# Wide GpSimd operations in a state scan: four channel tiles per instruction, two groups in the ring

## The chip, the cores and the metric

The kernel runs on one core of one Trainium2 chip. The metric is the device time of one launch in microseconds, the median of the runs. A core has five engines with instruction streams of their own: TensorE (PE in the profile) multiplies matrices into PSUM, VectorE (DVE) and GpSimd (POOL) do elementwise work, ScalarE (ACT) does functions and copies, and SyncE (SP) issues the DMAs. The engines meet only through semaphores.

## The reference

Per batch element (4 of them, 512 tokens, width 512) the reference runs two residual blocks of two parts each: a quantised linear pair and a routed gelu feed-forward network; then a state scan (Mamba style) and a mixture of low-rank maps. The change touches the scan alone, cut here to its core:

```python
A = -jnp.exp(A_log)                                  # [512 channels, 16 states]
def step(state, xs):
    d_t, B_t, C_t, u_t = xs
    dA = jnp.exp(d_t[..., None] * A)
    state = state * dA + (d_t * u_t)[..., None] * B_t[:, None, :]
    y_t = jnp.einsum('ben,bn->be', state, C_t)       # sum over the 16 states
    return (state, y_t)
y = y + D[None, :, None] * u
y = y * jax.nn.silu(z)
```

The input of the scan is the context tensor, which does not depend on the first block, so a scan can be worked on while the same batch's first block runs.

## The kernel before

Channels lie on the 128 partitions, in four tiles `e` (T = 4); time (512 steps) lies along the free axis. One scan **slot** is one pair of state index `n` and channel tile `e`, 128x512 elements; there are SLOTS = 64 of them in a batch, numbered `i = 4 n + e`. For each slot

- ScalarE computes the decay `dA = exp(delta * A)` into one of two PSUM buffers (`decay`, L573);
- GpSimd computes the **product** `ring[i % 8] = du[e] * Bs[n % 2]` (`dbu`, L427), three slots ahead of the scan (AHEAD = 3);
- VectorE **scans** it in place, `state = state * dA + product` (L1143), and **multiplies** the slot before it by C, which TensorE has broadcast to all partitions in PSUM (`cmul`, L1137);
- GpSimd **adds** the result to `y[e]` (`add_up`, L452).

The ring holds RING = 8 slots. The product of slot `i` waits for the add of slot `i - 8`; the scan waits for the product of its own slot; the add waits for the multiplication of its slot; the multiplication of slot `i - 1` is issued behind the scan of slot `i`. B is copied from PSUM to `Bs` (two buffers) by ScalarE (`evac_b`, L568), which waits until the products that read the old contents are done. All waits count semaphores: `dbu` and `ysum` rise by one per GpSimd instruction.

The order of the work is written out by hand. ORDER (L68 to L102) lists for each engine its stages in the order of issue, and `walk` (L314) issues them: the first batch's early stages, then a hardware loop over batches in which the late stages of the batch before (LATE, and the scan slots from SCAN_TAIL = 53 on) stand among the early stages of the present one, then the last batch's late stages. So scan slots stand between all other work. On VectorE the stages that the steps of the prediction name are: `gateup` and `silu` (L1241, L1243, after slots 3 and 4), `quant2` (smoothed, scales with L1208, then `clipped` with L1218, between slots 9 and 13), `down`, `mixed` and the statistics of layer norm f (L1066 to L1079, ahead of slot 17), its residual add L1269 (after slot 21), `x_keep` (four times L1281, after slot 44), `route0`, and, across the loop's edge, the statistics of q and z (after slots 55 and 57). Ahead of the scan stand `smooth1` with the diagonal L1189, `y_gate` (L1101), `y_add`, `ln_x` and `quant1`. On GpSimd small roots for the layer norms (L408, L410) and for the smoothing (L416) stand between the slots. L1101, L1189, L1241, L1243, L1269 and L1281 read two operands from SBUF; L1143, L1137, L1235, L1289, L1322 and L1327 read one from PSUM.

Two other users of the ring's memory: slots 6 and 7 hold the diagonal `dg1` until TensorE has read it (`smooth1_p`), and ScalarE's softplus uses all of it ahead of the first product.

Of the kernel before, what the change touches and what calls it, by code (L numbers as in the profile page):

```python
# [23 lines left out]
P = 128  # L24
B, L, DM = 4, 512, 512
DC = 256
F1 = 2048
NS, TAPS, DR = 16, 4, 16
KX, RX = 8, 64
T = L // P  # L30
# [4 lines left out]
SLOTS = NS * T  # L35
RING = 8
AHEAD = 3
BANKS = 2
B_CAST = (-6, -5)
C_CAST = 1  # L40
GROUPS = FK // 2
SCAN_TAIL = 53
LN_EPS = 1e-5
# [13 lines left out]
ALU = mybir.AluOpType  # L57
# [4 lines left out]
def pieces(*runs):  # L62

    return [(stage, k) for stage, first, n in runs for k in range(first, first + n)]
# [4 lines left out]
    "sp": pieces(("load", 0, 3), ("load_w", 0, 2), ("load_w2", 0, 1), ("store", 0, 1)),  # L69
    "pool": pieces(("scan", 53, 9), ("ln_q", 0, 1), ("gate_z", 0, 1), ("scan", 62, 2), ("scan_end", 0, 1), ("soft", 0, 1),  # L70
        ("gate_z", 1, 1), ("smooth1", 0, 1), ("weights", 0, 1), ("scan_go", 0, 1), ("ln_x", 0, 1), ("scan", 0, 6), ("smooth2", 0, 1),
        ("scan", 6, 11), ("ln_f", 0, 1), ("scan", 17, 36)),
    "act": pieces(("gelu1", 0, 4), ("scan", 53, 2), ("gelu1", 4, 2), ("scan", 55, 2), ("gelu1", 6, 1), ("scan", 57, 3), ("gelu1", 7, 1),
# [34 lines left out]

def is_late(stage, k):
    return stage in LATE or (stage == "scan" and k >= SCAN_TAIL)  # L110

# [17 lines left out]
def released(use, i):  # L129
# [13 lines left out]
FIRST, LOOP, LAST = range(3)  # L143
# [10 lines left out]
       "x_proj_p": 1, "x_proj_a": 1, "x_proj_v": 6, "dt_proj_p": T, "dt_proj_a": 2 * T + 3, "soft_v": 1, "soft_g": 2 * T,  # L154
       "evB": NS, "castB": NS, "castC": NS, "exp": SLOTS, "scan": SLOTS, "cmul": SLOTS, "dbu": SLOTS, "ysum": SLOTS,
       "y_gate_v": 2, "y_add_p": T, "y_add_v": T, "y_init": T,
# [10 lines left out]
def build(nc, x, fside, ctx_in, r_w, r_b, w1, b1, w2, b2, in_w, conv_w, conv_b, xp_w, dt_w, dt_b, a_log, d_skip,  # L167
          U, V, W1, bh, W2, bk, out):
    with ExitStack() as stack:
# [66 lines left out]
        du = sb("du", [P, T, L])  # L236
        y = sb("y", [P, T, L])
# [57 lines left out]
        def after(eng, what, b, k):  # L295

            n = b * PER[what] + k
            if not isinstance(n, int) or n > 0:
                eng.wait_ge(sems[what], n)
# [14 lines left out]
        def walk(name, eng, stages):  # L314

            for s, k in ORDER[name]:
                if not is_late(s, k):
                    stages[s](0, FIRST, k)
            with eng.Fori(1, B) as b:
                for s, k in ORDER[name]:  # L320
                    if s in ONCE:
                        continue
                    stages[s](b - 1 if is_late(s, k) else b, LOOP, k)
            for s, k in ORDER[name]:
                if is_late(s, k):
                    stages[s](B - 1, LAST, k)
# [59 lines left out]
        def _(pool):  # L386
# [31 lines left out]

            def dbu(b, i):
                n, e = divmod(i, T)  # L420
                if n == 0:
                    after(pool, "du_g", b, e + 1)
                after(pool, "evB", b, n + 1)
                after(pool, "ysum", b, i - RING + 1)
                if i == RING - 2:
                    after(pool, "smooth1_p", b, 2)
                nc.gpsimd.tensor_tensor(ring[:, i % RING, :], du[:, e, :], Bs[:, n % 2, :], ALU.mult).then_inc(sems["dbu"], 1)  # L427

# [14 lines left out]

            def add_up(b, i):

                n, e = divmod(i, T)
                after(pool, "cmul", b, i + 1)
                if i == 0:
                    after(pool, "y_init", b, T)
                if n:  # L450
                    after(pool, "ysum", b, i - T + 1)
                nc.gpsimd.tensor_tensor(y[:, e, :], y[:, e, :], ring[:, i % RING, :], ALU.add).then_inc(sems["ysum"], 1)  # L452

            def scan(b, when, i):
                if i + AHEAD < SLOTS:
                    dbu(b, i + AHEAD)
                if i:
                    add_up(b, i - 1)

            def scan_end(b, when, piece):  # L460
                add_up(b, SLOTS - 1)

# [13 lines left out]
        def _(act):  # L476
# [86 lines left out]
            def evac_b(b, n):  # L563
                after(act, "castB", b, n + 1)
                if n < 2:
                    after(act, "cmax1_p", b, n + 1)
                after(act, "dbu", b, (n - 1) * T)
                nc.scalar.activation(Bs[:, n % 2, :], bcB[:], ACT.Copy).then_inc(sems["evB"], 1)  # L568
# [418 lines left out]
        def _(dve):  # L987
# [109 lines left out]
            def y_gate(b, when, h):  # L1097
                lo, hi = h * T // 2, (h + 1) * T // 2
                after(dve, "gate_z_a", b, hi)
                after(dve, "ysum", b, SLOTS)  # L1100
                nc.vector.tensor_tensor(y[:, lo:hi, :], y[:, lo:hi, :], hb[:, lo:hi, :], ALU.mult).then_inc(sems["y_gate_v"], 1)  # L1101
# [37 lines left out]
            def scan(b, when, i):  # L1139
                after(dve, "exp", b, i + 1)  # L1140
                after(dve, "dbu", b, i + 1)
                r = ring[:, i % RING, :]
                nc.vector.tensor_tensor_scan(r, dA[:, i % 2, :], r, 0.0, ALU.mult, ALU.add).then_inc(sems["scan"], 1)  # L1143
                if i:
                    cmul(b, i - 1)
# [219 lines left out]
```

## Time and profile before

| | |
|---|---|
| median of 3 runs | 1261.03 us (1260.99 to 1262.66) |
| span of the profiled execution | 1263.9 us |
| mean granted TensorE clock | 0.818 of full speed |
| VectorE busy | 937.1 us (74%), 1148 instructions |
| TensorE busy | 906.3 us (72%), 3956 matmuls |
| GpSimd busy | 779.0 us (62%), 625 instructions |
| ScalarE busy | 644.4 us (51%), 922 instructions |
| GpSimd's adds (L452) | 256, 340.9 us |
| GpSimd's products (L427) | 256, 344.5 us |
| VectorE's scans (L1143) | 256, 310.9 us |
| VectorE's multiplications by C (L1137) | 256, 169.1 us |

A busy share is an average over stages with different limits, and no engine is near 100%. What sets the time is read from the waits and the timelines, stage by stage. In the rows below a timeline line gives the start and the duration in microseconds, engine, line, operation, the tiles written and read with their shapes, the count of merged instructions, and in brackets the idle time before it with its releaser. A batch lasts about 288 us; batch 1, the first that runs wholly in the loop, is the one read here (its scan runs from 395 to 597 us).

### The profile page before, as it was taken

How to read it: one execution, taken by the hardware profiler on the slowest of the kernel's cores; microseconds unless marked ns; L12 is line 12 of the kernel's file. 1: busy time of each engine (PE TensorE's matmuls, PEld its weight loads, DVE VectorE, ACT ScalarE, POOL GpSimd, SP SyncE). 2: the span in 40 equal slices, each digit the busy share in tenths (PEclk: the TensorE clock that was granted, in tenths of full speed). 3: DMA queues.
4: the chain of work that ended last, by engine and by line, in shares of the span. 5: the costliest groups of instructions: out<-in, count | busy, mean ns of one | idle time of the engine just before them, and what ended most of it. 6: DMA issues, size and time to landing. Idle time of an engine off the chain costs nothing.

```text
span 1263.9 us, 13340 instructions
## 1 busy us (share of the span) xinstructions
PE 906.3 (72%) x3956; PEld 502.4 (40%) x3956; DVE 937.1 (74%) x1148; ACT 644.4 (51%) x922; POOL 779.0 (62%) x625
## 2 busy tenths in 40 slices
PE   4423247797948488987858588988857588889588
PEld 2212126363325235554334235554234335555243
DVE  4789998869387988678387998678487998687311
ACT  2566346645726345836726345837626345847120
POOL 0158789976162779987171779987171779997000
PEclk9656558898788578988887678989887678999779
DMA  7303000000000002210100001310000000300000
GB/s 214 133 1 133 0 17 1 4 30 1 34 0 1 1 1 92 92 37 1 34 0 1 1 1 62 122 37 1 7 27 1 1 1 35 133 1 1 1 0 34
DMA packets 25806, 40.80 MB, mean 32 GB/s; under 512 B 7076, under 2 KB 9672, under 8 KB 25208
## 3 DMA queue, kind: packets, MB, share of 16 engines
q1 hardware_dynamic: 25720, 39.80, 9.0%
q8 instruction: 36, 0.59, 0.2%
q14 instruction: 50, 0.41, 0.1%
HBM read 35.60 MB, written 4.19 MB: 31 GB/s over the span
## 4 chain that ended last, share of the span: by engine, by line
PE 30%; DVE 21%; issue 19%; POOL 14%; ACT 12%; SPq 2%; DMA 1%; POOLq 0%; DVEq 0%; ACTq 0%
PE main L922 8%; PE main L740 8%; DVE ring L1143 6%; POOL ring L427 5%; POOL y L452 4%; PE main L975 3%; PE main L688 3%; DVE ring L1137 2%; PE main L756 2%; ACT fq L672 2%; POOL ring L434 1%; PE main L763 1%; PE main L770 1%; ACT L672 1%; ACT L573 1%
## 5 line engine op out<-in xcount | busy, mean ns | idle before, releaser
L452 POOL TENSOR_TENSOR y<-y,ring 128x512 f32<-128x512 f32 x256 | 340.9, 1333 | 165.2 <-ACT y L561 87.9
L1143 DVE TENSOR_TENSOR_SCAN ring<-dA,ring 128x512 f32<-128x512 f32 x256 | 310.9, 1216 | 60.5 <-ACT dA L573 55.9
L427 POOL TENSOR_TENSOR ring<-du,Bs 128x512 f32<-128x512 f32 x256 | 344.5, 1348 | 1.0 <-ACT Bs L568 1.0
L573 ACT ACTIVATE dA<-delta,A_c 128x512 f32<-128x512 f32 x256 | 174.1, 689 | 199.8 <-DVE ring L1143 198.9
L922 PE MATMUL main<-late,fq 128*128 128x512 f32 x512 | 234.1, 616 | 0.7 <-ACT fq L672 0.7
L1137 DVE TENSOR_TENSOR ring<-ring,bcC 128x512 f32<-128x512 f32 x256 | 169.1, 662 | 41.6 <-PE bcC L790 41.6
L740 PE MATMUL main<-hb,w_hl 128*128 128x256 f16 x1536 | 182.8, 280 | 18.4 <-ACT fq L672 9.3
L740 PEld LDWEIGHTS main<-hb,w_hl 128*128 128x128 f16 x1536 | 152.9, 101 | 51.0 <-ACT fq L672 12.4
L922 PEld LDWEIGHTS main<-late,fq 128*128 128x128 f32 x512 | 100.4, 198 | 126.8 <-issue 124.7
L434 POOL TENSOR_TENSOR ring<-ring,du 128x512 f32<-128x512 f32 x16 | 23.3, 1456 | 121.0 <-ACT ring L552 121.0
L790 PE MATMUL bcC<-bc,pick 96*128 96x512 bf16 x64 | 28.4, 444 | 63.4 <-DVE ring L1137 63.4
L672 ACT ACTIVATE fq<-main,vecs,down_by 128x256 f32<-128x256 f32 x128 | 63.2, 562 | 16.5 <-PE main L740 16.1
L975 PE MATMUL main<-UT,late 128*128 128x512 f32 x128 | 63.6, 647 | 2.1 <-DVE x L1327 1.2
L740 PE MATMUL main<-late,V_hl 128*128 128x512 f16 x192 | 58.2, 467 | 0.0
L740 PE MATMUL main<-late,W_hl 128*128 128x512 f16 x192 | 51.8, 436 | 4.4 <-DVE late L1055 4.4
L573 ACT ACT_TABLE_LOAD x40 | 51.3, 1283 | 0.7
L688 PE MATMUL main<-ident,xn 128*128 128x128 f32 x128 | 23.6, 344 | 37.9 <-DVE xn L1218 25.8
L672 ACT ACT_TABLE_LOAD x36 | 46.2, 1283 | 5.1 <-issue 4.5
L756 PE MATMUL main<-Bs,in_T 128*128 128x512 f32 x64 | 40.7, 783 | 10.3 <-DVE delta L1094 5.3
L568 ACT ACTIVATE Bs<-bcB 128x512 f32<-128x512 f32 x64 | 37.1, 580 | 17.5 <-PE bcB L776 17.5
L776 PE MATMUL bcB<-bc,pick 96*128 96x512 bf16 x64 | 29.2, 456 | 20.1 <-ACT Bs L568 20.1
L1094 DVE SCALAR_TENSOR_TENSOR delta<-main,conv_c,delta 128x511 f32<-128x511 f32 (+2 forms) x48 | 35.5, 748 | 7.9 <-ACT delta L521 6.6
(230 smaller groups left out, 1330.3 us busy)
## 6 DMA issues: line engine op xcount, KB each, us to landing
late<-in_L_ffn_w_dram SPq DMA_DIRECT2D x5, 4096.0 KB, 15.1
xc<-in_x_dram SPq DMA_DIRECT2D x4, 1024.0 KB, 5.1
fq<-in_fside_BxS2xS_dram SPq DMA_DIRECT2D x4, 1024.0 KB, 5.3
out_dram<-x SPq DMA_DIRECT2D x4, 1024.0 KB, 11.7
c_sb<-in_ctx_dram SPq DMA_DIRECT2D x4, 512.0 KB, 9.9
late<-in_L_ffn_V_dram SPq DMA_DIRECT2D x1, 1024.0 KB, 13.5
late<-in_L_ffn_U_dram SPq DMA_DIRECT2D x8, 128.0 KB, 4.9
y<-in_L_ffn_W_dram SPq DMA_DIRECT2D x1, 1024.0 KB, 6.5
```

The costliest lines, as they stand in the source:

```text
L427: nc.gpsimd.tensor_tensor(ring[:, i % RING, :], du[:, e, :], Bs[:, n % 2, :], ALU.mult).then_inc(sems["dbu"], 1)
L452: nc.gpsimd.tensor_tensor(y[:, e, :], y[:, e, :], ring[:, i % RING, :], ALU.add).then_inc(sems["ysum"], 1)
L568: nc.scalar.activation(Bs[:, n % 2, :], bcB[:], ACT.Copy).then_inc(sems["evB"], 1)
L573: nc.scalar.activation(dA[:, i % 2, :], delta[:, e, :], ACT.Exp, scale=A_c[:, e, n:n + 1]).then_inc(sems["exp"], 1)
L672: nc.scalar.activation(gT[:, f, :], src, ACT.Gelu_apprx_tanh, bias=b1_c[:, f:f + 1], scale=down_by[:, 0:1]).then_inc(sems[f"up{h}_a"], 1)
L688: return nc.tensor.transpose(dst, src, ident[0:src.shape[0], 0:src.shape[0]])
L740: m = nc.tensor.matmul(bank, left(a, k), right(c, k), start=(k == 0 and n == 0), stop=(k == DK - 1 and n == 2))
L756: m = nc.tensor.matmul(bank, in_T[:, k, e * P:(e + 1) * P], ctxT[:, k, :], start=(k == 0), stop=(k == CK - 1))
L922: m = nc.tensor.matmul(bank, gT[:, f, i * P:(i + 1) * P], w2_sb[:, f, :], start=(f == 0), stop=(f == FK - 1))
L975: m = nc.tensor.matmul(bank, xnd[:, j, i * P:(i + 1) * P], UT[:, j, :], start=(j == 0), stop=(j == T - 1))
L1137: nc.vector.tensor_tensor(r, r, bcC[:], ALU.mult).then_inc(sems["cmul"], 1)
L1143: nc.vector.tensor_tensor_scan(r, dA[:, i % 2, :], r, 0.0, ALU.mult, ALU.add).then_inc(sems["scan"], 1)
```

## The change

GpSimd's product and add each take all four channel tiles of one state index in one instruction of 128x2048 elements; `Bs` is broadcast over the four tiles. The ring keeps its 8 slots and now holds two groups of four. AHEAD is one group. The add of a group waits for the multiplications of all four of its slots, the product of a group waits for the add of the group two before it, and in `scan` the add of group `g - 1` is issued ahead of the product of group `g + 1` (before, the product came first). VectorE's scan waits for the product of its group. GpSimd's places in ORDER are renumbered in groups, and its part of a scan that falls into the next iteration starts at group 13; ScalarE's, TensorE's and VectorE's orders stay as they were, as does everything that these engines compute.

```diff
-AHEAD = 3
+WIDE = 4
+WIDES = SLOTS // WIDE
+RING_WIDES = RING // WIDE
+AHEAD = 1
...
-SCAN_TAIL = 53
+SCAN_TAIL = {"pool": 13, "act": 53, "pe": 53, "dve": 53}
...
-    "pool": pieces(("scan", 53, 9), ("ln_q", 0, 1), ("gate_z", 0, 1), ("scan", 62, 2), ("scan_end", 0, 1), ("soft", 0, 1),
-        ("gate_z", 1, 1), ("smooth1", 0, 1), ("weights", 0, 1), ("scan_go", 0, 1), ("ln_x", 0, 1), ("scan", 0, 6), ("smooth2", 0, 1),
-        ("scan", 6, 11), ("ln_f", 0, 1), ("scan", 17, 36)),
+    "pool": pieces(("scan", 13, 2), ("ln_q", 0, 1), ("gate_z", 0, 1), ("scan", 15, 1), ("scan_end", 0, 1), ("soft", 0, 1),
+        ("gate_z", 1, 1), ("smooth1", 0, 1), ("weights", 0, 1), ("scan_go", 0, 1), ("ln_x", 0, 1), ("scan", 0, 2), ("smooth2", 0, 1),
+        ("scan", 2, 2), ("ln_f", 0, 1), ("scan", 4, 9)),
...
-            def dbu(b, i):
-                n, e = divmod(i, T)
+            def dbu(b, g):
+                n, e = divmod(g * WIDE, T)
+                at = g % RING_WIDES * WIDE
                 if n == 0:
-                    after(pool, "du_g", b, e + 1)
+                    after(pool, "du_g", b, e + WIDE)
                 after(pool, "evB", b, n + 1)
-                after(pool, "ysum", b, i - RING + 1)
-                if i == RING - 2:
+                after(pool, "ysum", b, g - RING_WIDES + 1)
+                if g == RING_WIDES - 1:
                     after(pool, "smooth1_p", b, 2)
-                nc.gpsimd.tensor_tensor(ring[:, i % RING, :], du[:, e, :], Bs[:, n % 2, :], ALU.mult).then_inc(sems["dbu"], 1)
+                nc.gpsimd.tensor_tensor(ring[:, at:at + WIDE, :], du[:, e:e + WIDE, :],
+                                        Bs[:, n % 2, :].unsqueeze(1).broadcast_to([P, WIDE, L]), ALU.mult).then_inc(sems["dbu"], 1)
...
-            def add_up(b, i):
-
-                n, e = divmod(i, T)
-                after(pool, "cmul", b, i + 1)
-                if i == 0:
+            def add_up(b, g):
+
+                e = g * WIDE % T
+                at = g % RING_WIDES * WIDE
+                after(pool, "cmul", b, (g + 1) * WIDE)
+                if g == 0:
                     after(pool, "y_init", b, T)
-                if n:
-                    after(pool, "ysum", b, i - T + 1)
-                nc.gpsimd.tensor_tensor(y[:, e, :], y[:, e, :], ring[:, i % RING, :], ALU.add).then_inc(sems["ysum"], 1)
-
-            def scan(b, when, i):
-                if i + AHEAD < SLOTS:
-                    dbu(b, i + AHEAD)
-                if i:
-                    add_up(b, i - 1)
+                if g * WIDE >= T:
+                    after(pool, "ysum", b, g - T // WIDE + 1)
+                nc.gpsimd.tensor_tensor(y[:, e:e + WIDE, :], y[:, e:e + WIDE, :], ring[:, at:at + WIDE, :], ALU.add).then_inc(sems["ysum"], 1)
+
+            def scan(b, when, g):
+                if g:
+                    add_up(b, g - 1)
+                if g + AHEAD < WIDES:
+                    dbu(b, g + AHEAD)
...
                 after(dve, "exp", b, i + 1)
-                after(dve, "dbu", b, i + 1)
+                after(dve, "dbu", b, i // WIDE + 1)
```

The last pair of lines is taken from VectorE's `scan`. In the same way ScalarE's wait ahead of copying B, and `y_gate`'s wait for the last add, now count groups.

## Rows read from the trace of the kernel before

**Rows 1.** VectorE by line: operation, count | busy us, mean ns | idle, releasers

```profile
L1143 DVE TENSOR_TENSOR_SCAN ring<-dA,ring 128x512 f32<-128x512 f32 x256 | 310.9, 1216 | 60.5 <-ACT dA L573 55.9 <-POOL ring L427 2.8 <-issue 1.7
```

**Rows 2.** timeline of all engines, 567 to 569 us: start, duration, engine, line, operation

```profile
567.23 0.69 DVE L1137 TENSOR_TENSOR ring<-ring,bcC 128x512 f32<-128x512 f32 x1 [6.88 <-PE bcC L790]
...
568.00 1.26 POOL L452 TENSOR_TENSOR y<-y,ring 128x512 f32<-128x512 f32 x1 [3.31 <-DVE ring L1137]
```

**Rows 3.** GpSimd's groups by line, columns as in rows 1

```profile
L410 POOL TENSOR_TENSOR nmr_x<-mean_x,rs_x 128x4 f32<-128x4 f32 x4 | 0.8, 202 | 0.3
```

**Rows 4.** timeline of GpSimd, the split of the weights, 92 to 102 us

```profile
92.06 6.13 POOL L467 TENSOR_TENSOR w_hl<-late,w_hl 128x2048 f16<-128x2048 f32 x1
...
98.16 4.05 POOL L467 TENSOR_TENSOR w_hl<-late,w_hl 128x2048 f16<-128x2048 f32 x1
```

**Rows 5.** timeline of GpSimd, three adds in a row

```profile
307.38 3.72 POOL L452 TENSOR_TENSOR y<-y,ring 128x512 f32<-128x512 f32 x3
```

**Rows 6.** timeline of VectorE, 88 to 103 us

```profile
88.10 6.16 DVE L1048 SCALAR_TENSOR_TENSOR V_hl<-x,up_by,V_hl 128x2048 f16<-128x2048 f32 x1
...
98.81 3.43 DVE L1208 TENSOR_SCALAR sc<-rm 128x8 f32<-128x8 f32 x1
```

**Rows 7.** timeline of VectorE around slots 20 and 21, 470 to 476 us

```profile
470.21 1.21 DVE L1143 TENSOR_TENSOR_SCAN ring<-dA,ring 128x512 f32<-128x512 f32 x1
...
473.63 2.29 DVE L1269 TENSOR_TENSOR xc<-xc,xn 128x2048 f32<-128x2048 f32 x1
```

**Rows 8.** timeline of all engines, head of batch 1, 361 to 367 us

```profile
361.50 5.68 POOL L427 TENSOR_TENSOR ring<-du,Bs 128x512 f32<-128x512 f32 x3 [0.32 <-ACT Bs L568]
...
361.72 2.12 DVE L1189 TENSOR_TENSOR ring<-ident,sv 128x1024 f32<-128x1024 f32 x1
...
363.77 2.28 DVE L1101 TENSOR_TENSOR y<-y,hb 128x1024 f32<-128x1024 f32 x1
```

**Rows 9.** timeline of VectorE, slot 3's multiplication and silu, 406 to 412 us

```profile
406.68 0.66 DVE L1137 TENSOR_TENSOR ring<-ring,bcC 128x512 f32<-128x512 f32 x1
...
407.61 1.61 DVE L1241 SCALAR_TENSOR_TENSOR xn<-xn,hb 128x1024 f32<-128x1024 f32 x1 [0.27 <-ACT xn L640]
...
409.26 2.17 DVE L1243 SCALAR_TENSOR_TENSOR hb<-xn,hb 128x1024 f32<-128x1024 f32 x1
```

**Rows 10.** timeline of VectorE, smooth2 to the clip of c_sb, 421 to 444 us

```profile
421.99 1.22 DVE L1183 TENSOR_SCALAR sv<-sq 128x2 f32<-128x2 f32 x1 [0.82 <-POOL sq L416]
...
427.72 0.66 DVE L1137 TENSOR_TENSOR ring<-ring,bcC 128x512 f32<-128x512 f32 x1
...
434.89 0.17 DVE L1208 TENSOR_SCALAR sc<-rm 128x8 f32<-128x8 f32 x1
...
441.75 0.66 DVE L1137 TENSOR_TENSOR ring<-ring,bcC 128x512 f32<-128x512 f32 x1
...
442.99 0.68 DVE L1218 TENSOR_SCALAR c_sb<-c_sb 128x1024 f32<-128x1024 f32 x1
```

**Rows 11.** timeline of GpSimd behind the root of layer norm f

```profile
464.84 1.27 POOL L427 TENSOR_TENSOR ring<-du,Bs 128x512 f32<-128x512 f32 x1
```

**Rows 12.** timeline of VectorE, slots 27 to 36, 495 to 515 us

```profile
495.68 0.66 DVE L1137 TENSOR_TENSOR ring<-ring,bcC 128x512 f32<-128x512 f32 x1
...
503.58 1.22 DVE L1143 TENSOR_TENSOR_SCAN ring<-dA,ring 128x512 f32<-128x512 f32 x1
...
513.42 1.22 DVE L1143 TENSOR_TENSOR_SCAN ring<-dA,ring 128x512 f32<-128x512 f32 x1 [2.91 <-ACT dA L573]
```

**Rows 13.** timeline of VectorE, x_keep, 537 to 544 us

```profile
537.22 6.04 DVE L1281 SCALAR_TENSOR_TENSOR x<-b_bc,sig,xc 128x512 f32<-128x512 f32 x4
```

**Rows 14.** timeline of VectorE, statistics of q and z, 576 to 585 us

```profile
576.00 0.93 DVE L1072 TENSOR_SCALAR mean_q<-st_q 128x4 f32<-128x4 f32 x1
...
578.68 0.66 DVE L1137 TENSOR_TENSOR ring<-ring,bcC 128x512 f32<-128x512 f32 x1
...
583.16 1.23 DVE L1074 SCALAR_TENSOR_TENSOR ve_z<-st_z 128x2 f32<-128x2 f32 x1
```

More of the change, by code:

```diff
@@ L106, with is_late @@
 ONCE = {"weights", "load_w"}
-def is_late(stage, k):
-    return stage in LATE or (stage == "scan" and k >= SCAN_TAIL)
+def is_late(name, stage, k):
+    return stage in LATE or (stage == "scan" and k >= SCAN_TAIL[name])
 TAKES = {"ctx_t": [CK], "in_proj": [1] * T, "x_proj": [1], "y_add": [T], "dt_proj": [T], "cmax1": [1, 1], "xt_x": [T], "smooth1": [2], "hid": [1] * DK,
@@ L154 @@
        "x_proj_p": 1, "x_proj_a": 1, "x_proj_v": 6, "dt_proj_p": T, "dt_proj_a": 2 * T + 3, "soft_v": 1, "soft_g": 2 * T,
-       "evB": NS, "castB": NS, "castC": NS, "exp": SLOTS, "scan": SLOTS, "cmul": SLOTS, "dbu": SLOTS, "ysum": SLOTS,
+       "evB": NS, "castB": NS, "castC": NS, "exp": SLOTS, "scan": SLOTS, "cmul": SLOTS, "dbu": WIDES, "ysum": WIDES,
        "y_gate_v": 2, "y_add_p": T, "y_add_v": T, "y_init": T,
@@ L316, in walk @@
             for s, k in ORDER[name]:
-                if not is_late(s, k):
+                if not is_late(name, s, k):
                     stages[s](0, FIRST, k)
@@ L322, in walk @@
                         continue
-                    stages[s](b - 1 if is_late(s, k) else b, LOOP, k)
+                    stages[s](b - 1 if is_late(name, s, k) else b, LOOP, k)
             for s, k in ORDER[name]:
-                if is_late(s, k):
+                if is_late(name, s, k):
                     stages[s](B - 1, LAST, k)
@@ L442, in scan_go @@
                     dbu(b, i)
-            def add_up(b, i):
-                n, e = divmod(i, T)
-                after(pool, "cmul", b, i + 1)
-                if i == 0:
-                    after(pool, "y_init", b, T)
-                if n:
-                    after(pool, "ysum", b, i - T + 1)
-                nc.gpsimd.tensor_tensor(y[:, e, :], y[:, e, :], ring[:, i % RING, :], ALU.add).then_inc(sems["ysum"], 1)
-            def scan(b, when, i):
-                if i + AHEAD < SLOTS:
-                    dbu(b, i + AHEAD)
-                if i:
-                    add_up(b, i - 1)
+            def add_up(b, g):
[3 more added lines that the diff above has]
+                if g == 0:
+                    after(pool, "y_init", b, T)
+                if g * WIDE >= T:
[6 more added lines that the diff above has]
+                    dbu(b, g + AHEAD)
             def scan_end(b, when, piece):
-                add_up(b, SLOTS - 1)
+                add_up(b, WIDES - 1)
             def weights(b, when, piece):
@@ L566, in evac_b @@
                     after(act, "cmax1_p", b, n + 1)
-                after(act, "dbu", b, (n - 1) * T)
+                after(act, "dbu", b, (n - 1) * T // WIDE)
                 nc.scalar.activation(Bs[:, n % 2, :], bcB[:], ACT.Copy).then_inc(sems["evB"], 1)
@@ L1099, in y_gate @@
                 after(dve, "gate_z_a", b, hi)
-                after(dve, "ysum", b, SLOTS)
+                after(dve, "ysum", b, WIDES)
                 nc.vector.tensor_tensor(y[:, lo:hi, :], y[:, lo:hi, :], hb[:, lo:hi, :], ALU.mult).then_inc(sems["y_gate_v"], 1)
```

## The prediction, made from the kernel before alone

> **What bounds the kernel now.** The table of busy shares comes first: no engine is full and VectorE is the fullest, so the bound is a chain between engines. Next I read what VectorE waited for ahead of its scans (the grouped view): 55.9 us for ScalarE's decay, and only 2.8 us in 256 scans for GpSimd's product [rows 1]. So GpSimd is not late today. The ring lets it run three slots ahead of the scan and fall up to five behind, and this slack hides its work. Last I read the timelines of VectorE and GpSimd side by side through batch 1 (360 to 597 us of the span): VectorE runs nearly without a gap through that stretch, so whatever stalls it there moves everything behind it, unless a wait on another engine is long enough to swallow the stall. The end of a batch has such a wait: 6.88 us for the broadcast of C ahead of slot 52's multiplication [rows 2]. The question is therefore where VectorE will stand still in the new order.
>
> **One wide instruction on GpSimd.** A 4-element operation takes 0.20 us [rows 3] and a 512-element one 1.26 us [rows 2]: 2.09 ns for each further element, hence 0.20 + 2044 x 2.09 ns = 4.47 us for 2048 elements, my value W. No such instruction is in the trace. Its ends: 4.05 us, the undisturbed 2048-element split of the weights, which has f16 operands [rows 4]; and 4.96 us, four times the 1.24 us at which three narrow ones follow each other [rows 5]. I take 4.47 because it comes from f32 operations of the same lines. The Trainium skill (GPSIMD Engine Reference, section 3.1, Elementwise: side-by-side cycle accounting) gives 4497 ns for an f32 add of this size; with that in place of W the sum below would be 2 us larger. A hand-off over a semaphore costs 0.08 us (the multiplication ends at 567.92, the add starts at 568.00) [rows 2].
>
> **What VectorE and GpSimd do to each other.** At 88.10 VectorE begins a 2048-element operation with two operands in SBUF and needs 6.16 us; GpSimd begins its next split at 92.06 and needs 6.13 instead of 4.05. VectorE waited for the split in progress to finish, then GpSimd waited for VectorE. At 98.81 a tiny VectorE operation on 8 elements lasts 3.43 us, until 102.24, which is where the split begun at 98.16 ends (102.21) [rows 4, 6]. So such an operation waits for the whole GpSimd instruction in progress, and what it loses grows with that instruction's length. The scan and the multiplication by C read one operand from PSUM and are not hit; the operations on small statistics, clips and gates between them are. The Trainium skill states the rule that speaks against this change (Advanced Engine Details and Errata, section VectorE Performance Modes): VectorE's second SBUF port is shared with GpSimd, so instructions that need it block each other. The trace agrees [rows 4, 6]; without it the sum would be that of rival 1.
>
> **The new order.** The add of group g-1 now waits for the multiplication of its last slot, which VectorE does after the first scan of group g. Behind it on GpSimd is the product of group g+1, which also waits for that add, since the ring holds two groups; and VectorE's first scan of group g+1 waits for that product. From the end of that multiplication to that scan there now lie at least R = 2 W + 3 x 0.08 = 9.18 us. The wide instructions also stand in the way of the operations above. Batch 1, step by step (own time of a two-operand VectorE operation: 2.29 us for 2048 elements [rows 7], so 1.1 for 1024 and 0.57 for 512):
>
> 1. Head of the batch. The first product starts at 361.50 and ends at 365.97; the diagonal (L1189) and the gate (L1101) wait for it and end at 365.97 + 2.2 = 368.17 instead of 366.05 [rows 8]: **+2.1**. The chain from the gate over y_add to the next layer norm moves with it.
> 2. Silu. Slot 3's multiplication ends at 407.34, add 0 starts 0.08 later, before L1241 (407.61). L1241 waits for the add, the product of group 2 waits for L1241, L1243 waits for that product: 407.42 + 4.47 + 1.1 + 4.47 + 1.1 = 418.56 instead of 411.43 [rows 9]: **+7.1**.
> 3. Quant2, scales. Slot 7's multiplication ends at 428.38; add 1 and the next product hold the port until 437.48; L1208 wants it at 434.89 [rows 10]: **+2.6**.
> 4. Quant2, clip. Slot 11's multiplication ends at 442.41; add 2 runs to 446.96; the clip of c_sb, begun at 442.99, ends near 447.6 instead of 443.67 [rows 10]: **+3.9**.
> 5. Layer norm f. Its root now stands ahead of add 3 and the product of group 5. Both start where the first narrow product starts today, at 464.84, and end at 473.94; slot 20 is scanned at 470.21 [rows 7, 11]: **+3.7**.
> 6. L1269. Slot 20's scan is followed by slot 19's multiplication, which ends about 1.8 us after the scan began (1.21 and 0.66, slightly overlapped) [rows 7, 9]; add 4 holds the port to 476.55, then L1269 runs to 478.84 instead of 475.92 [rows 7]: **+2.9**.
> 7. Too little between two groups. From the end of slot 27's multiplication (496.34) to slot 32's scan are 7.24 us today; from slot 31's (1.8 after 503.58, so near 505.4) to slot 36's scan 8.05 [rows 12]. R asks for 9.18: **+1.9 and +1.1**.
> 8. The four operations of x_keep, 537.22 to 543.26 [rows 13]. The first passes, then add, second, product, third and fourth: 0.57 + 4.47 + 0.57 + 4.47 + 1.14 = 11.2 us instead of 6.04: **+5.2**.
> 9. Tail, statistics of z. Slot 55's multiplication ends at 579.34; add 13 and the product of group 15 hold the port until 588.44, and L1074 ends there instead of at 584.39 [rows 14]: **+4.1**.
> 10. Given back: four small waits for narrow instructions vanish, as GpSimd is then idle; the first is L1183 (1.22, with 0.17 undisturbed), the last L1072 of the q statistics (0.93) [rows 10, 14]. Together about **-3.5**.
>
> Free of cost: slot 52's scan comes 2.8 us late, under the 6.88 us wait [rows 2]; the last add, 3.2 us longer, ends some 50 us ahead of the gate that reads it [rows 5, 8]; the roots for smooth2 and the q norm come no later, since GpSimd has then nothing in front of them but finished work.
>
> Sum: 2.1 + 7.1 + 2.6 + 3.9 + 3.7 + 2.9 + 3.0 + 5.2 + 4.1 - 3.5 = 31.1 us a batch. The same lines recur in all four batches, so 4 x 31.1 = 124 us; the first batch is ordered a little differently at its head and I cost it the same. Added to the profiled span, 1263.9 + 124 = 1388; the median of the runs lies 2.9 us below that span, so the forecast is **1385 us**. W enters 17 times in a batch: 0.42 less gives 7.1 a batch less (1357), 0.49 more gives 8.3 a batch more (1418).
>
> **The rivals.**
> *Rival 1, the ring alone:* VectorE gets its turn inside a wide instruction as it does today. Then only the two-group ring costs: steps 5 and 7: 6.7 a batch, 27 in all, **1288**. Against it: V_hl and L1208 waited to the end of a 2048-element instruction [rows 4, 6]. For it: only two such cases.
> *Rival 2, hidden anyway:* waits of VectorE on TensorE and ScalarE swallow the stalls, **1261**. For it speaks 6.88 us in one place [rows 2]; against it, that VectorE's own late output is what TensorE and ScalarE wait for in steps 1 to 5, so their work moves along.
> *Rival 3, faster:* one long turn in place of four short ones. Steps 2 and 8 lose 1.7 and 3.8 us to narrow instructions today, step 1 about 2, step 10 gives back 3.5. If the wide pair always ended ahead of VectorE's next two-operand operation, 11 a batch would go: 1261 - 44 = **1217**. It decides if such an operation stands over 9 us behind the multiplication that starts the add; in steps 2 to 6 it stands 0.3 to 6.5 us behind.
> *Rival 4, the wide form is no cheaper or dearer:* four rows cost 4.96 us or more, for the broadcast of B is not in the trace in this form: **1418 and up**.
>
> **How the numbers follow.** Forecast with its bounds (1357 to 1418) 0.72; rival 1, or something between it and the forecast (1285 to 1357) 0.14; rival 2, 0.03; rival 3, 0.04; above 1418, 0.07. The range 1305 to 1420 leaves out rivals 2 and 3, the lower half of rival 1's share and most of the upper tail, 0.2 together. A difference of 0.2% (2.5 us) is about what a measurement of this kernel can tell from no change. Faster: rival 3 with half of rival 2's scatter, 0.05; same 0.02; slower 0.93.
>
> **What would show it.** GpSimd's two lines with 64 instructions each and means of 4.5 us or somewhat more (some wait for VectorE). L1243 near 5.5 us instead of 2.17, the clip of c_sb near 4.6, L1269 near 5.2, two of the x_keep operations near 5 us. VectorE's idle time before its scan, charged to the product, of about 7 us a batch instead of 2.8 in the whole run. A batch of about 319 us between the same scans. The forecast is wrong if L1243 stays near 2 us (rival 1), if VectorE's waits on TensorE shrink by what its stalls grow (rival 2), or if the wide instruction is far from 4.5 us.

## The result: 1396.8 us instead of 1261.3, and the profile after

The changed kernel takes **1396.76 us** (1394.16 to 1397.89), the kernel before beside it 1261.26: a ratio of 1.106, 95% interval 1.104 to 1.108. The profiled execution spans 1394.7 us at a mean granted clock of 0.786; before, 1263.9 and 0.818. In the changed file the line numbers are shifted: the product stands at L431 (L427), the add at L458 (L452), the multiplication by C at L1143 (L1137), the scan at L1149 (L1143), and VectorE's other lines six further on.

The grouped view first (operation, shapes, count | busy us, mean ns | idle before, releasers), after:

```profile
L431 POOL TENSOR_TENSOR ring<-du,Bs 128x2048 f32<-128x2048 f32 x64 | 302.9, 4733 | 8.7 <-ACT Bs L574 0.9
L458 POOL TENSOR_TENSOR y<-y,ring 128x2048 f32<-128x2048 f32 x64 | 292.2, 4565 | 301.6 <-DVE ring L1143 301.6
...
L1149 DVE TENSOR_TENSOR_SCAN ring<-dA,ring 128x512 f32<-128x512 f32 x256 | 311.1, 1217 | 119.7 <-POOL ring L431 77.7 <-ACT dA L579 38.5 <-issue 3.2
L1143 DVE TENSOR_TENSOR ring<-ring,bcC 128x512 f32<-128x512 f32 x256 | 169.0, 662 | 15.2 <-PE bcC L796 15.0
...
L1287 DVE SCALAR_TENSOR_TENSOR x<-b_bc,sig,xc 128x512 f32<-128x512 f32 x16 | 45.0, 2870 | 0.0
...
L1249 DVE SCALAR_TENSOR_TENSOR hb<-xn,hb 128x1024 f32<-128x1024 f32 x4 | 21.6, 5399 | 0.1
```

The change did to GpSimd what it says: its product and add fall from 685 us to 302.9 + 292.2 = 595. GpSimd was not the bound, and 90 us less of its work buys nothing. The scan's own time is the same, its idle time doubles, from 60.5 to 119.7 [rows 1], and VectorE becomes **busier** with the same 1148 instructions: 1026.5 us instead of 937.1. Of the 130.8 us of longer span, 89.4 are instructions of VectorE that last longer because they stand still in the middle, and 41.4 are idle time.

The timeline of batch 1 shows both kinds (start, duration, engine, line, operation, count, idle before it; VectorE and GpSimd side by side, at the end a row of TensorE):

```profile
436.38 4.51 POOL L458 TENSOR_TENSOR y<-y,ring 128x2048 f32<-128x2048 f32 x1 [27.57 <-DVE ring L1143]
436.48 5.49 DVE L1247 SCALAR_TENSOR_TENSOR xn<-xn,hb 128x1024 f32<-128x1024 f32 x1 [0.18 <-ACT xn L646]
441.04 5.29 POOL L431 TENSOR_TENSOR ring<-du,Bs 128x2048 f32<-128x2048 f32 x1
442.01 5.40 DVE L1249 SCALAR_TENSOR_TENSOR hb<-xn,hb 128x1024 f32<-128x1024 f32 x1
...
468.94 2.77 DVE L1214 TENSOR_SCALAR sc<-rm 128x8 f32<-128x8 f32 x1
...
478.82 4.55 DVE L1224 TENSOR_SCALAR c_sb<-c_sb 128x1024 f32<-128x1024 f32 x1
...
505.38 4.53 POOL L458 TENSOR_TENSOR y<-y,ring 128x2048 f32<-128x2048 f32 x1
510.05 4.53 POOL L431 TENSOR_TENSOR ring<-du,Bs 128x2048 f32<-128x2048 f32 x1
514.61 1.22 DVE L1149 TENSOR_TENSOR_SCAN ring<-dA,ring 128x512 f32<-128x512 f32 x1 [3.47 <-POOL ring L431]
518.04 5.11 DVE L1275 TENSOR_TENSOR xc<-xc,xn 128x2048 f32<-128x2048 f32 x1
...
553.27 1.22 DVE L1149 TENSOR_TENSOR_SCAN ring<-dA,ring 128x512 f32<-128x512 f32 x1 [3.31 <-POOL ring L431]
...
588.29 11.24 DVE L1287 SCALAR_TENSOR_TENSOR x<-b_bc,sig,xc 128x512 f32<-128x512 f32 x4
...
639.42 4.40 DVE L1082 SCALAR_TENSOR_TENSOR mean_z<-st_z,mean_z 128x2 f32<-128x2 f32 x1
...
666.70 5.33 PE L769 MATMUL main<-u,xp_T 128*48 128x512 f32 x8 [2.81 <-ACT u L533]
```

Add, L1247, product and L1249 take turns, one whole instruction at a time: L1247 ends 1.08 us behind the add (441.97 against 440.89), the product 4.36 us behind L1247, L1249 1.08 us behind the product. So L1249 needs 5.40 us where it needed 2.17 [rows 9]. The clip of c_sb (4.55, before 0.68 [rows 10]), L1275 (5.11, before 2.29 [rows 7]), x_keep (11.24, before 6.04 [rows 13]) and a z statistic of two elements (4.40) tell the same. At 514.61 and 553.27 the scan itself waits, for the product that stands behind the last add: the ring.

### The profile page after: what moved, and what is told of

Its sections match the earlier page's. It is cut to its first block, busy times and chain, and to the rows that moved or that the text cites. A ratio compares the mean times of both kernels' runs of the same rounds, so it can differ in the third digit from the quotient of the medians.

```text
span 1394.7 us, 12462 instructions
## 1 busy us (share of the span) xinstructions
PE 919.0 (66%) x3948; PEld 511.8 (37%) x3956; DVE 1026.5 (74%) x1148; ACT 645.2 (46%) x922; POOL 707.9 (51%) x241
## 4 chain that ended last, share of the span: by engine, by line
issue 27%; DVE 25%; POOL 20%; PE 18%; ACT 9%; DMA 1%; SPq 0%; DVEq 0%; POOLq 0%; ACTq 0%
POOL y L458 10%; PE main L746 6%; POOL ring L431 5%; DVE ring L1149 5%; DVE ring L1143 3%; DVE x L1287 3%; PE main L694 2%; PE main L762 2%; PE main L928 2%; PE main L769 1%; POOL ring L439 1%; DVE delta L1100 1%; DVE rm L1209 1%; PE main L776 1%; POOL delta L441 1%
## 5 line engine op out<-in xcount | busy, mean ns | idle before, releaser
L458 POOL TENSOR_TENSOR y<-y,ring 128x2048 f32<-128x2048 f32 x64 | 292.2, 4565 | 301.6 <-DVE ring L1143 301.6
L1149 DVE TENSOR_TENSOR_SCAN ring<-dA,ring 128x512 f32<-128x512 f32 x256 | 311.1, 1217 | 119.7 <-POOL ring L431 77.7
L431 POOL TENSOR_TENSOR ring<-du,Bs 128x2048 f32<-128x2048 f32 x64 | 302.9, 4733 | 8.7 <-ACT Bs L574 0.9
L746 PE MATMUL main<-hb,w_hl 128*128 128x256 f16 x1536 | 191.5, 289 | 10.9 <-issue 5.7
L1143 DVE TENSOR_TENSOR ring<-ring,bcC 128x512 f32<-128x512 f32 x256 | 169.0, 662 | 15.2 <-PE bcC L796 15.0
L746 PEld LDWEIGHTS main<-hb,w_hl 128*128 128x128 f16 x1536 | 158.4, 104 | 50.1 <-issue 11.7
L796 PE MATMUL bcC<-bc,pick 96*128 96x512 bf16 x64 | 31.4, 490 | 125.3 <-DVE ring L1143 125.1
L678 ACT ACTIVATE fq<-main,vecs,down_by 128x256 f32<-128x256 f32 x128 | 63.4, 563 | 15.2 <-PE main L746 14.8
L981 PE MATMUL main<-UT,late 128*128 128x512 f32 x128 | 59.5, 612 | 2.1 <-DVE x L1333 1.2
L796 PEld LDWEIGHTS bcC<-bc,pick 96*128 96x128 bf16 x64 | 6.7, 105 | 147.2 <-DVE ring L1143 144.6
L746 PE MATMUL main<-late,W_hl 128*128 128x512 f16 x192 | 48.2, 414 | 4.5 <-DVE late L1061 4.5
L694 PE MATMUL main<-ident,fq 128*128 128x128 f32 x80 | 15.2, 343 | 49.6 <-DVE fq L1255 45.4
```

The lines of the kernel that those rows point to most:

```text
L431: nc.gpsimd.tensor_tensor(ring[:, at:at + WIDE, :], du[:, e:e + WIDE, :], Bs[:, n % 2, :].unsqueeze(1).broadcast_to([P, WIDE, L]), ALU.mul ...
L458: nc.gpsimd.tensor_tensor(y[:, e:e + WIDE, :], y[:, e:e + WIDE, :], ring[:, at:at + WIDE, :], ALU.add).then_inc(sems["ysum"], 1)
L678: nc.scalar.activation(gT[:, f, :], src, ACT.Gelu_apprx_tanh, bias=b1_c[:, f:f + 1], scale=down_by[:, 0:1]).then_inc(sems[f"up{h}_a"], 1)
L694: return nc.tensor.transpose(dst, src, ident[0:src.shape[0], 0:src.shape[0]])
L746: m = nc.tensor.matmul(bank, left(a, k), right(c, k), start=(k == 0 and n == 0), stop=(k == DK - 1 and n == 2))
L981: m = nc.tensor.matmul(bank, xnd[:, j, i * P:(i + 1) * P], UT[:, j, :], start=(j == 0), stop=(j == T - 1))
```

## The experiments

The theory: the loss has two parts. The **port** (a VectorE operation with two operands in SBUF, a clip or a small statistic waits for a whole GpSimd instruction, and these are now four times as long; so the two engines do not meet through semaphores alone) and the **ring** (two groups leave at least two wide instructions between the end of a group's multiplications and the scan of the next but one). Rivals hold one of the two for the whole. All times below are medians, each with a ratio to the kernel before on the same chip and its 95% interval. The diffs are cut to their core; in each kernel the lines shift by a few.

**1. The wide instructions issued as four narrow ones**, everything else as changed (two groups, waits by group, order):

```diff
-                nc.gpsimd.tensor_tensor(ring[:, at:at + WIDE, :], du[:, e:e + WIDE, :],
-                                        Bs[:, n % 2, :].unsqueeze(1).broadcast_to([P, WIDE, L]), ALU.mult).then_inc(sems["dbu"], 1)
+                for k in range(WIDE):
+                    nc.gpsimd.tensor_tensor(ring[:, at + k, :], du[:, e + k, :], Bs[:, n % 2, :], ALU.mult).then_inc(sems["dbu"], 1)
...
+                for k in range(WIDE):
+                    nc.gpsimd.tensor_tensor(y[:, e + k, :], y[:, e + k, :], ring[:, at + k, :], ALU.add).then_inc(sems["ysum"], 1)
```

> The changed kernel's order, its two-group ring and its waits for whole groups, but each wide instruction is issued as four of 512 elements again. Theory 1 (port and ring): VectorE waits for one narrow instruction only, so the stalls of steps 1 to 4, 6, 8 and 9 fall to what they were before; what stays is the ring: between two groups 8 narrow instructions at 1.24 us, about 10.1 us, which costs about 4.5 at the layer norm f and 8 in five gaps, 12.5 us a batch, so about 1311 us (1295 to 1330). Theory 2 (the two-group ring and its order alone cost the 135 us): nothing is won, 1397 us or more, since four narrow instructions are no shorter than a wide one.

Measured 1349.03 us, ratio 1.068 (1.065 to 1.070); between the theories. The grouped view of this kernel:

```profile
L1150 DVE TENSOR_TENSOR_SCAN ring<-dA,ring 128x512 f32<-128x512 f32 x256 | 311.1, 1217 | 164.2 <-POOL ring L432 133.6 <-ACT dA L580 27.5 <-issue 2.8
L1288 DVE SCALAR_TENSOR_TENSOR x<-b_bc,sig,xc 128x512 f32<-128x512 f32 x16 | 23.1, 1500 | 0.0
...
L1250 DVE SCALAR_TENSOR_TENSOR hb<-xn,hb 128x1024 f32<-128x1024 f32 x4 | 8.7, 2170 | 0.1
```

The port's part is gone: the silu line is back at 2170 ns, x_keep at 1500, and VectorE's busy time at 935.2 us. What stays is idle time in front of the scan, 133.6 us for the product. So the two-group ring, filled by narrow instructions, costs far more by itself than I had put it at: slots 13 to 16 +3.6, 17 to 20 +4.7 and 24 to 44 +8.0, some 16 us in batch 1. With four narrow instructions the hand-over is longer (4 x 1.24 = 4.96 for one group instead of 4.5, more where VectorE cuts in). And the product of group 4 is late here; in the wide kernel it ends 0.66 us ahead of slot 16's scan, as a clip that stalled for 3.9 us has held that scan up. No run has the two-group ring alone with wide instructions.

**2. A third group in the ring**, wide instructions kept (the third group lies on the memory of `u`, free by then), and the product of group g+1 issued ahead of the add of group g-1:

```diff
-RING = 8
+RING = 12
...
             def scan(b, when, g):
-                if g:
-                    add_up(b, g - 1)
                 if g + AHEAD < WIDES:
                     dbu(b, g + AHEAD)
+                if g:
+                    add_up(b, g - 1)
```

> The changed kernel with a ring of three groups: the third group lies where u is kept, which is dead once y is initialised, so the product of group g+1 no longer waits for the add of group g-1 and is issued ahead of it. Theory 1: steps 5 and 7 go (about 7.3 us a batch), step 6 nearly, step 2 shrinks from 7.0 to about 4, step 9 to about 0, the other port stalls stay: 60 to 75 us above the kernel before, about 1330 us (1315 to 1350). Theory 2 (ring alone): all of the loss goes, about 1262 us. Theory 3 (port alone, ring free): 1397 us.

Measured 1348.75 us, ratio 1.067 (1.064 to 1.069). First the grouped view, then the timeline of VectorE in batch 1:

```profile
L1152 DVE TENSOR_TENSOR_SCAN ring<-dA,ring 128x512 f32<-128x512 f32 x256 | 310.6, 1215 | 53.0 <-ACT dA L582 48.9 <-POOL ring L433 2.3 <-issue 1.7
...
L1252 DVE SCALAR_TENSOR_TENSOR hb<-xn,hb 128x1024 f32<-128x1024 f32 x4 | 21.6, 5400 | 0.1
```

```profile
441.25 4.46 DVE L1192 TENSOR_SCALAR sv<-sq 128x2 f32<-128x2 f32 x1 [0.82 <-POOL sq L419]
460.88 4.17 DVE L1227 TENSOR_SCALAR hb<-hb 128x1024 f32<-128x1024 f32 x1
```

The scan's wait for the product falls to 2.3 us in the whole run, less than the 2.8 of before, and the stretches of steps 5 and 7 are back at the times of before. Yet the kernel is 7% slower: the port alone (VectorE is busy for 1028.5 us, 91.4 more than before, and the span is 82.8 longer). The products, which now run earlier, have found new victims (the operation behind the smoothing root, at 441.25, was 1.22 us [rows 10]). Against the 130.8 us of both, the ring with narrow instructions (experiment 1) costs 84.2 us of span and the wide instructions with a free ring 82.8: they overlap, since either hides part of the other.

**3. Add 0 held back until silu is done:**

```diff
                 if g == 0:
                     after(pool, "y_init", b, T)
+                    after(pool, "silu_v", b, 2)
```

> The changed kernel with one more wait: GpSimd's add of group 0 waits until VectorE has finished silu. Theory 1: L1247 and L1249, 4.4 and 5.4 us now, fall to about 1.2 each, and the later add and product still end well before slot 8 needs them (24 us lie between); 8 us a batch less, about 1365 us (1360 to 1375). Theory 2 (ring and order): the add starts later, so nothing can be won, 1397 us or more.

Measured 1372.59 us, ratio 1.086 (1.084 to 1.089). The timeline of this kernel:

```profile
434.88 1.23 DVE L1248 SCALAR_TENSOR_TENSOR xn<-xn,hb 128x1024 f32<-128x1024 f32 x1 [0.18 <-ACT xn L647]
436.14 1.23 DVE L1250 SCALAR_TENSOR_TENSOR hb<-xn,hb 128x1024 f32<-128x1024 f32 x1
...
442.19 4.51 POOL L431 TENSOR_TENSOR ring<-du,Bs 128x2048 f32<-128x2048 f32 x1
444.79 1.96 DVE L1316 TENSOR_TENSOR lg<-lg,mxl 128x32 f32<-128x32 f32 x1
```

Silu is undisturbed, even against before (slots 4 to 5: 8.4 us shorter than in the changed kernel). But the product now starts 9.3 us behind the scan of slot 4 (442.19 against 432.89) instead of 6.5, and meets the router's softmax: L1316, 32 elements, takes 1.96 us and ends with it (slots 5 to 7: 1.8 us longer). A gate moves a collision; what it is worth is known only when the place it moves to is looked up.

**4. The root of layer norm f one group later on GpSimd**, behind the product of group 5:

```diff
-        ("scan", 2, 2), ("ln_f", 0, 1), ("scan", 4, 9)),
+        ("scan", 2, 3), ("ln_f", 0, 1), ("scan", 5, 8)),
```

> The changed kernel with GpSimd's root of layer norm f issued behind add 3 and the product of group 5 instead of ahead of them. Theory 1: the wait of 3.5 us ahead of slot 20's scan goes (step 5), 14 us in all, about 1383 us (1379 to 1388); the other stalls stay. Theory 3 (only the port costs, the order costs nothing): no difference, 1397 us.

Measured 1384.35 us, ratio 1.095 (1.093 to 1.097), the expected number within 1.4 us. In batch 1 the stretch from slot 17 to slot 20, 3.55 us longer in the changed kernel, is at its old 5.80 us, with instructions as wide as before the edit. So step 5 hangs on the root's place in the queue, ahead of a whole group. That the sum came so close is partly luck: batch 1 is 5.1 us shorter and the first batch only 0.1, as the gap behind its scan is 2.7 us longer there, at a granted clock of 0.76 instead of 0.83.

**5. Two channel tiles to an instruction**, four groups in the ring, two ahead:

```diff
-WIDE = 4
+WIDE = 2
...
-AHEAD = 1
+AHEAD = 2
```

> The changed kernel with two channel tiles per instruction instead of four (1024 elements, four groups in the ring, two groups ahead); a size halved. By the line through the measured lengths an instruction takes about 2.35 us. Theory 1: VectorE waits for half as long an instruction, and the ring has slack again: head +2, silu +3, clip +1.7, L1269 +1, x_keep +1, z statistics +1, less 2 for waits that vanish, about 8 us a batch, near 1293 us (1278 to 1310). Theory 2 (the ring of two groups alone): 1263 us. Theory 4 (any instruction over several tiles costs the same): near 1397 us.

Measured 1295.00 us, ratio 1.026 (1.024 to 1.028), as expected. In the grouped view of this kernel each victim stands between before and after: silu 3250 ns (2170 and 5399), x_keep 2087 (1581 and 2870).

```profile
L1287 DVE SCALAR_TENSOR_TENSOR x<-b_bc,sig,xc 128x512 f32<-128x512 f32 x16 | 32.5, 2087 | 0.0
L1249 DVE SCALAR_TENSOR_TENSOR hb<-xn,hb 128x1024 f32<-128x1024 f32 x4 | 13.0, 3250 | 0.1
...
L431 POOL TENSOR_TENSOR ring<-du,Bs 128x1024 f32<-128x1024 f32 x128 | 315.3, 2465 | 1.0 <-ACT Bs L574 1.0
```

The loss grows with the length of GpSimd's instruction (medians of 1.27, 2.36 and 4.52 us): 32 us of median with two tiles, 135 with four, where the ring is shorter too.

**6. Everything moved out of the way.** Rival 3 of the prediction asked what wide instructions bring if they never meet such an operation. Here: three groups in the ring, products and adds listed one by one in GpSimd's order, and products held back until the operations they would meet are done.

```diff
+GATE = {2: ("silu_v", 2), 3: ("smooth2_v", 6), 4: ("quant2_v", 7), 5: ("down_v", 1), 6: ("ln_f_v", 11), 11: ("ln_f_v", 12), 12: ("x_keep_v", 4)}
...
+    "pool": pieces(("prod", 14, 1), ("add", 12, 1), ("prod", 15, 1), ("ln_q", 0, 1), ("gate_z", 0, 1), ("add", 13, 3), ("soft", 0, 1),
+        ("gate_z", 1, 1), ("smooth1", 0, 1), ("weights", 0, 1), ("prod", 0, 1), ("ln_x", 0, 1), ("prod", 1, 2), ("add", 0, 1), ("smooth2", 0, 1),
+        ("prod", 3, 1), ("add", 1, 1), ("prod", 4, 1), ("add", 2, 1), ("prod", 5, 1), ("ln_f", 0, 1), ("add", 3, 1))
+        + [p for g in range(6, 14) for p in (("prod", g), ("add", g - 2))],
...
+                elif g in GATE:
+                    after(pool, GATE[g][0], b, GATE[g][1])
```

> Wide instructions in a ring of three groups (as in the run with twelve slots), and each product or add whose start would fall on one of VectorE's two-operand operations waits until that operation is done: products 0, 2, 3, 4, 5, 6, 11 and 12 wait for the gate y and the diagonal, silu, smooth2, the clips, down, L1269, sig and x_keep; product 15 is issued ahead of add 13, and add 13 behind the statistics of z. Theory 1: neither the ring nor the port costs anything, and what VectorE loses to narrow instructions in the kernel before (silu 1.7, smooth2 1.9, clip 0.8, x_keep 3.8, statistics 2.5, head 2, in all near 12 us a batch) is won too, less a few us for products that come late: about 1225 us (1212 to 1245), faster than the kernel before. Rival: VectorE's port waits in the kernel before hide behind TensorE and ScalarE, and their removal wins nothing: 1263 us.

Measured 1242.99 us, ratio 0.985 (0.983 to 0.988): **faster than before** by 1.5%, though at the upper end of what was expected. The grouped view of this kernel, and below it its timeline at the q statistics:

```profile
L1153 DVE TENSOR_TENSOR_SCAN ring<-dA,ring 128x512 f32<-128x512 f32 x256 | 310.8, 1215 | 63.6 <-ACT dA L583 59.1 <-issue 2.8 <-POOL ring L435 1.6
L1291 DVE SCALAR_TENSOR_TENSOR x<-b_bc,sig,xc 128x512 f32<-128x512 f32 x16 | 10.9, 743 | 0.0
...
L1253 DVE SCALAR_TENSOR_TENSOR hb<-xn,hb 128x1024 f32<-128x1024 f32 x4 | 4.9, 1226 | 0.1
```

```profile
564.05 4.50 POOL L435 TENSOR_TENSOR ring<-du,Bs 128x2048 f32<-128x2048 f32 x1 [6.05 <-ACT Bs L578]
564.10 4.47 DVE L1089 SCALAR_TENSOR_TENSOR ve_q<-ve_q,dif_q 128x4 f32<-128x4 f32 x1
```

Silu and x_keep now run below their times of before, and VectorE's busy time is 909.6 us against 937.1: 27.5 less, for 23.9 less of span. Some collisions are left. The one shown costs most: the last product, started when its copy of B has come, runs over an operation on four elements. Besides it, in each later batch an operation of the router's softmax (L1319, 32 elements) lasts 1.84 us instead of 0.19, and in the first batch the two clips right ahead of the scan last 5.5 us each.

**7. The same with four narrow instructions in place of each wide one** (the edit of experiment 1 on top of 6):

> The kernel of the gated run with each wide instruction issued as four of 512 elements: same order, ring and waits. Theory 1 (the gain comes from keeping the two engines off the port, and the wide form adds only its shorter total): a product and an add together take 9.9 us instead of 9.1, so where the schedule is tight (product 4 before slot 16, product 12 before slot 48) up to 1 us each is lost, and a starved tiny operation may cost 1 or 2 more: 4 to 20 us slower than the gated run, and still faster than the kernel before. Rival (the gain comes from the wide form): 1263 us or more.

Measured 1227.59 us, ratio 0.973 (0.971 to 0.976). The expectation fell: narrow is not slower but 15 us faster. So what made 6 faster than before is order, ring and gates together (no run separates the three), and the width takes something back.

**8. Kernel 6 with the root of layer norm q ahead of the last product:**

```diff
-("prod", 15, 1), ("ln_q", 0, 1), ("gate_z", 0, 1)
+("ln_q", 0, 1), ("prod", 15, 1), ("gate_z", 0, 1)
```

> The gated kernel with wide instructions, and on GpSimd the root of layer norm q placed ahead of the product of group 15 instead of behind it; nothing else changes and nothing is left out. In the gated kernel that product starts at 564.05 in batch 1, when B's copy has come, and VectorE's last operation on the q statistics, begun at 564.10, lasts 4.47 us instead of 0.16. Theory (the wide gated kernel is behind the gated one with narrow instructions by such collisions with whole wide instructions): with the root first the product starts near 565.2, the q statistics pass undisturbed, and the product ends near 569.7, about 1 us after the z statistics begin. So 4.3 us are saved and 1 lost in each batch: 13 us of 1243, about 1230 (1225 to 1236), nearly the time of the narrow one (1227.6). Rival (the rest of the difference lies in the first batch and in slower wide instructions, and the wait at the q statistics is hidden by the wait on B's copy): 1239 to 1246, no change from the gated kernel.

Measured 1234.64 us, ratio 0.977 (0.974 to 0.979). The timeline of this kernel:

```profile
561.88 0.16 DVE L1089 SCALAR_TENSOR_TENSOR ve_q<-ve_q,dif_q 128x4 f32<-128x4 f32 x1
563.38 4.53 POOL L435 TENSOR_TENSOR ring<-du,Bs 128x2048 f32<-128x2048 f32 x1
...
566.81 1.13 DVE L1082 TENSOR_SCALAR mean_z<-st_z 128x2 f32<-128x2 f32 x1
```

The q statistics pass in 0.16 us and the z statistics lose 1 us, as expected: 3.2 us less between slots 54 and 58 in each of the two loop batches read. Of the 13 us expected 8 reach the end by the medians, 11 by the ratios. Against 7 there are 7 us left by the medians, 4 by the ratios, and the intervals overlap (0.974 to 0.979, 0.971 to 0.976). By the spans it is 7.5 us. Of these, 4.0 lie ahead of the first scan of the run, where nothing keeps the first products off two clips; in this kernel and, below it, in 7 (timeline):

```profile
106.50 5.51 DVE L1228 TENSOR_SCALAR xn<-xn 128x2048 f32<-128x2048 f32 x1
111.94 5.53 DVE L1228 TENSOR_SCALAR fq<-fq 128x2048 f32<-128x2048 f32 x1
```

```profile
106.48 2.28 DVE L1229 TENSOR_SCALAR xn<-xn 128x2048 f32<-128x2048 f32 x1
108.69 2.29 DVE L1229 TENSOR_SCALAR fq<-fq 128x2048 f32<-128x2048 f32 x1
```

That is the port once more, and the first scan starts at 117.4 instead of 113.4. For the other 3.5 us no cause is shown; the granted clock differs too (between the scans of batches 1 and 2 kernel 8 needs 88.1 us at 0.79, kernel 7 84.4 at 0.86). Nothing shows a gain from the width itself.

## Why the prediction was right, and where it was not

The forecast was a median of 1385 us; 1396.8 came, 11.8 above it and within the range. The steps account for 6.8 of that: they were to lengthen the span by 124 us, and it grew by 130.8. The other 5.0 are the last term of the sum, which set the median 2.9 us below the profiled span; it lies 2.1 above it. Batch 1 by its steps, measured between the scans that enclose each step (after less before; step 1 from the start of the first product to the end of the gate):

| step | predicted | measured |
|---|---|---|
| 1 head | +2.1 | +2.2 |
| 2 silu | +7.1 | +7.0 |
| 3 scales | +2.6 | +2.6 |
| 4 clip | +3.9 | +3.9 |
| 5 root of layer norm f | +3.7 | +3.6 |
| 6 L1269, now L1275 | +2.9 | +2.8 |
| 7 short gaps, slots 24 to 44 | +3.0 | +3.8 |
| 8 x_keep | +5.2 | +5.2 |
| 9 statistics of z | +4.1 | +4.0 |
| 10 given back | -3.5 | -3.5 |
| TensorE's stretches, not in the sum | 0 | +3.1 |
| all other stretches | 0 | -0.2 |
| batch | 31.1 | 34.5 |

- **W and the turns.** W was 4.47; the shortest wide product took 4.497 us and the median 4.52. The Trainium skill's figure for an f32 add of this size is 4497 ns (GPSIMD Engine Reference, section 3.1). The trace agrees: the shortest wide add took 4.498 us. Experiments 1, 5 and 6 bear out the blocking, on which steps 2, 3, 4, 6, 8 and 9 rest. The Trainium skill (SBUF — State Buffer, section "Summary: rules for kernel authors") has it that when VectorE runs in a two-port mode, or has two inputs in SBUF while GpSimd reads SBUF, the second to issue is blocked until the first has finished. The trace of the changed kernel agrees (L1249 needs 5.40 us beside a product, and 1.23 undisturbed in experiment 3); the operation in the last section waits longer than this rule says, and there the measurement decides.
- **The missing term.** Between slots 16 and 17 (+1.1) and between the last scan of batch 1 and the first of batch 2 (+4.1, of which step 1 explains 2.2) the chain runs through TensorE. I had priced no change of its clock. The view by windows (engines' busy time, then the granted clock), after and then before, over the same work, and with it a row of TensorE before, to be set beside the one at 666.70:

```profile
488.43:505.26 16.83, 14.66 (x38) 4.49 (x36) 11.41 (x21) 1.78 (x3) 1.06 (x2) 0.70 0.00 0
...
644.00:651.00 7.00, 1.62 (x7) 1.50 (x8) 5.90 (x8) 5.59 (x8) 3.43 (x5) 0.74 0.00 0
...
664.50:676.50 12.00, 8.41 (x14) 2.36 (x14) 5.24 (x10) 6.69 (x11) 0.00 (x0) 0.78 0.00 0
```

```profile
448.72:464.41 15.69, 13.85 (x39) 4.30 (x38) 12.13 (x20) 1.85 (x4) 6.70 (x6) 0.78 0.00 1
...
585.00:592.00 7.00, 3.07 (x14) 1.44 (x12) 5.91 (x7) 5.79 (x8) 5.27 (x5) 0.99 0.00 0
...
605.00:617.00 12.00, 8.04 (x16) 2.29 (x16) 5.28 (x10) 8.28 (x13) 0.00 (x0) 0.95 0.00 1
```

```profile
607.53 3.63 PE L763 MATMUL main<-u,xp_T 128*48 128x512 f32 x8 [2.81 <-ACT u L527]
```

  The granted clock, a mean over the levels of 2.4 and 1.2 GHz, is 0.70 instead of 0.78 of full speed in the one stretch and 0.78 instead of 0.95 in the other, where eight matmuls need 5.33 us (row at 666.70) and needed 3.63. TensorE had been idler ahead of that (1.62 us busy of 7, before 3.07). The stretch from slot 16 to 17 is longer at a lower clock within one kernel too: before, 15.69 us at 0.78 in batch 1 and 14.09 at 0.82 in batch 2; after, 16.83 at 0.70 and 15.69 at 0.78; in experiment 5, 16.89 at 0.70 and 12.40 at 0.92 (in experiment 1, where slot 16's scan itself comes late, 15.59 at 0.69). That VectorE's stalls lowered it fits the rows; no run isolates that, and the clock varies between batches of one kernel as well.
- **Step 7** priced two gaps, +1.9 and +1.1; they came out at +2.1 and +1.2, since R is 9.3 and not 9.18. The three gaps beside them, which I had not priced, add +0.4, -0.2 and +0.3.
- **Step 9** named L1074; it was the lines ahead and behind, L1078 (1.68 us) and L1082 (4.40). The price was the same.
- **One sign was wrong.** I wrote 7 us a batch of scan idle for the product; it is 77.7 in all. The wait took the place of others: VectorE's wait for TensorE's broadcast fell from 41.6 to 15.2 us, for the decay from 55.9 [rows 1] to 38.5. A releaser's name is that of the last to come, and waits change their name when one grows.
- **The first batch** does not cost "the same": scan 0 stands 6.1 us later (the two clips ahead of it take 5.52 and 5.54 us instead of 2.29 each: the same blocking, at a place that no step names), and from it to batch 1 there are only 22.8 us more instead of 31.1. With 34.5, 34.5 and 33.0 for the others this makes the 130.8.
- **The rivals.** Rival 1 (the ring alone, 1288): experiment 1 leaves only the ring, with narrow instructions, and costs 1349. With wide ones the ring's own steps, 5 and 7, came out nearly as priced (+3.6 and +3.8), and what else the ring would cost without the stalls, no run with wide instructions shows. Rival 2 was half there: the two waits just named did shrink, by 26.4 and 17.4 us, but 74.9 us more for the product stand in their place, and VectorE's stalls come on top. Rival 3 (1217) needed the collisions gone: experiments 6 and 8 get to 1243 and 1235, but the narrow form gains at least as much by the same order. Its terms were a little high: undisturbed, steps 2 and 8 gain 1.4 and 3.3 us in batch 1 of experiment 6, not 1.7 and 3.8.

## What to carry to other kernels

Before joining instructions on GpSimd, list VectorE's operations with two operands in SBUF (and its clips and small statistics) and see which of them stand within one such instruction of its start: each pays up to its whole length, and in batch 1 eleven paid 1.3 to 4.3 us each. Count buffers in instructions, not in bytes: eight slots were a slack of several instructions for narrow work and none for groups of four. Where GpSimd has slack, spend it on *when* it runs, not on fewer instructions: narrow instructions in the new order, with a third group in the ring and gates where VectorE needs the port, were 2.7% faster than the kernel before.

## What the runs showed of the hardware

A narrow instruction does not always give VectorE its turn at its end. In the trace of before, in the first batch, an operation on four elements waits through GpSimd's queue until that pauses (timeline):

```profile
230.54 5.37 DVE L1274 TENSOR_SCALAR sig<-th 128x4 f32<-128x4 f32 x1
...
234.61 1.27 POOL L427 TENSOR_TENSOR ring<-du,Bs 128x512 f32<-128x512 f32 x1
237.69 1.26 POOL L452 TENSOR_TENSOR y<-y,ring 128x512 f32<-128x512 f32 x1 [1.81 <-DVE ring L1137]
```

GpSimd's instructions start there every 1.22 us and last 1.27 to 1.28, so one begins before the one ahead has ended; L1274 gets through at 235.91, right behind the end of the last in the row (235.88). Between two wide instructions that have to wait for each other by a semaphore lie 0.15 us (440.89 to 441.04), and there VectorE gets its turn. But the missing pause alone does not decide it: ahead of the first scan of the same trace the products at 106.20, 107.87 and 110.08 also begin 0.04 us before the one ahead has ended, and the two clips beside them get their turn after one instruction each (2.29 us). What makes the difference is not shown. What surprised me too: the saving of a wide instruction itself is small: 4.52 us for what takes 4 x 1.24 back to back.
